# Graph attention over edges: order of the expansion, the edge MLP and the gathers

## What was changed

In the edge stage:

- GpSimd has one semaphore for each of the sixteen tiles of a buffer, and starts a gather only when the one three before it has landed; the products wait for the two tiles that they read.
- TensorE's expansion runs six quads ahead instead of five and stands behind the quad's sums.
- The MLP matmuls are spread: two in each quad instead of four in two quads of four, with the first half of a group one group earlier. The first score matmuls of the next group go into quad 0 instead of quad 1.
- The windows of query rows are four deep instead of two, and the loads are placed accordingly.
- The exponentials share the buffer of the forward maximum, with a wait on each side.

To make room in SBUF, some buffers get shorter lives: splitting the source indices into two digits (six VectorE operations on 128 x 784) moves from the preparation to the head of the experts' stage, and a bf16 copy of the identity matrix is made later. These parts are left out of the diff below.

```diff
...
         SW = 7 * H
-        NW = 2
+        NW = 4
         w1 = sb("w1", [P, D])
...
         gmx = sb("gmx", [P, EW])
-        ex = sb("ex", [P, EW])
+        ex = fmx
         exg = sb("exg", [EW, GT * H])
...
         idx_ready = sem("idx_ready")
-        rows_in = [[sem(f"rows_in{p}{q}", kept=K.kept) for q in range(NQ)] for p in range(2)]
+        rows_in = [[sem(f"rows_in{p}_{t}", kept=K.kept) for t in range(GT)] for p in range(2)]
         qw_in = [sem(f"qw_in{s}") for s in range(NW)]
...
                 load_windows(X, X)
-            for X in range(NW, NW + AHEAD):
-                sp.wait_ge(q_done, 2 * (X - NW + 1))
-                load_windows(X, X % NW)
-                if X - NW == 1:
-                    sp.wait_ge(slots_ready, 2)
-                    load_segments(1, 0)
-                    sp.wait_ge(hid_done, 4)
-                    load_ef(1, 0)
-                if X - NW == 3:
-                    sp.wait_ge(slots_ready, 4)
-                    load_segments(1, 1)
-                    sp.wait_ge(hid_done, 8)
-                    load_ef(1, 1)
+            sp.wait_ge(hid_done, 4)
+            load_ef(1, 0)
+            sp.wait_ge(hid_done, 8)
+            load_ef(1, 1)
+            for X in range(AHEAD + 1):
+                sp.wait_ge(q_done, 2 * (X + 1))
+                load_windows(X + NW, X % NW)
+                if X in (1, 3):
+                    sp.wait_ge(slots_ready, X + 1)
+                    load_segments(1, X // 2)
             sp.wait_ge(slots_ready, 6)
             load_segments(2, 0)
+            sp.wait_ge(hid_done, 12)
+            load_ef(2, 0)

...
                         Q = G * NQ + q
-                        X = Q + AHEAD + NW
-                        if there(X, NX):
-                            sp.wait_ge(q_done, 2 * (Q + AHEAD + 1))
-                            load_windows(X, (q + 1) % NW)
                         sp.wait_ge(row_ready, QT * (Q + 1))
                         store(Q, q % 2)
-                        if q in (1, 2) and there(G + 2, EG):
-                            sp.wait_ge(hid_done, 8 * (G + 1) + 4 * q)
-                            load_ef(G + 2, q - 1)
+                        if there(Q + AHEAD + 1, NX):
+                            sp.wait_ge(q_done, 2 * (Q + AHEAD + 2))
+                        if there(Q + AHEAD + 1 + NW, NX):
+                            load_windows(Q + AHEAD + 1 + NW, (q + AHEAD + 1) % NW)
+                        if q == 1 and there(G + 2, EG):
+                            sp.wait_ge(hid_done, 8 * (G + 2))
+                            load_ef(G + 2, 1)
+                        if q == 3 and there(G + 3, EG):
+                            sp.wait_ge(hid_done, 8 * (G + 2) + 4)
+                            load_ef(G + 3, 0)
                         if q in (1, 3) and there(G + 2 + q // 2, EG):
...
             pool.memset(qw[:], 0.0).then_inc(qw_zeroed, 1)
+
+            LAG = 3
+
+            def landed(it, p, t):
+
+                if t >= 0:
+                    pool.wait_ge(rows_in[p][t], 16 * (it + 1))
+                elif p:
+                    pool.wait_ge(rows_in[0][t], 16 * (it + 1))
+                else:
+                    wait(pool, rows_in[1][t], 16 * it)

...
                         wait(pool, vals_ready, (G - 2) * NQ + q + 1)
-                        pool.nop(nofuse=True)
                         for t in range(q * QT, (q + 1) * QT):
+                            landed(it, p, t - LAG)
+                            pool.nop(nofuse=True)
                             pool.indirect_dma_start(kv[p][:, t, :], None, K.kv_d,
                                                     bass.IndirectOffsetOnAxis(ap=idx[p][:, t:t + 1], axis=0)
-                                                    ).then_inc(rows_in[p][q], 16)
+                                                    ).then_inc(rows_in[p][t], 16)

...

-                if h == 0:
-                    dve.wait_ge(rows_in[pp][s], QT * 16 * (g + 1))
+                for t in (2 * h, 2 * h + 1):
+                    dve.wait_ge(rows_in[pp][s * QT + t], 16 * (g + 1))
                 dve.wait_ge(q_done, 2 * X + h + 1)
...
                 wait(dve, max_kept, 2 * G)
+                wait(dve, ex_turned, G)
                 dve.tensor_tensor_scan(fmx[:], neg[p][:, 0:EW], st[:], -BIG, ALU.add, ALU.max).then_inc(fmx_ready, 1)
...
                 wait(act, ex_turned, G)
+                act.wait_ge(max_kept, 2 * G + 2)
                 act.activation(ex[:], st[:], ACT.Exp).then_inc(ex_ready, 1)
...

-            for half in range(2):
+            for G, half in ((0, 0), (0, 1), (1, 0)):
                 for k in range(4):
-                    hidden(0, half, k)
+                    hidden(G, half, k)
             scores(0)
...
                             scores(G + 1)
+                        if there(G + 1 + q // 2, EG):
+                            for k in range(2):
+                                hidden(G + 1 + q // 2, 1 - q // 2, 2 * (q % 2) + k)
+                        if q == 0:
+                            if p == 0:
+                                mix_first(it)
+                            else:
+                                mix_second(it)
                         if q == NQ - 1 and not more:
...
                         for t in range(QT):
-                            if t % 2 == 0 and q < 2 and more:
-                                hidden(G + 1, q, t)
-                                hidden(G + 1, q, t + 1)
-                            if t == 0 and q == 0:
-                                if p == 0:
-                                    mix_first(it)
-                                else:
-                                    mix_second(it)
                             if t == 0:
...

-                pe.wait_ge(qw_in[s % NW], (QT + 1) * 16 * (2 * g + s // NW + 1))
+                pe.wait_ge(qw_in[s % NW], (QT + 1) * 16 * (NQ // NW * g + s // NW + 1))
                 pe.wait_ge(slots_ready, X + 1)
...
                 scores(0, half)
+            for k in range(4):
+                hidden(1, 0, k)
             for X in range(NQ):
...
             turn_exponents(0)
+            queries(NQ + 1, 1, 1)

...
                         Q = G * NQ + q
-                        X = Q + AHEAD
-                        if more and q == 1:
+                        X = Q + AHEAD + 1
+                        if more and q == 0:
                             scores(G + 1, 0)
                         if more and q == 2:
                             scores(G + 1, 1)
                         if more and q == 3:
                             query_scores(G + 1)
-                        if q == 3 and not more:
-                            mix_hidden(it, G)
-                        if more and q < 2:
-                            hidden(G + 1, q, 0)
-                            hidden(G + 1, q, 1)
-                        if there(X, NX):
-                            queries(X, (q + 1) % NQ, G + 1 if q < NQ - 1 else G + 2)
+                        if there(G + 1 + q // 2, EG):
+                            for k in range(2):
+                                hidden(G + 1 + q // 2, 1 - q // 2, 2 * (q % 2) + k)
                         if q == 0:
                             if p == 0:
                                 mix_query(it)
                             else:
                                 mix_hidden(it, G)
-                        pe.wait_ge(hot_ready, Q + 1)
-                        pe.wait_ge(vals_ready, Q + 1)
-                        pe.wait_ge(exv_ready, Q + 1)
-                        for t in range(QT):
-                            if t == 2 and more and q < 2:
-                                hidden(G + 1, q, 2)
-                                hidden(G + 1, q, 3)
-                            T = Q * QT + t
-                            wait(pe, row_ready, T - 1)
-                            pe.matmul(ps_o[t % 2][:, 0:RW], onehot[q % 2][:, t, :], vals[q % 2][:, t, :],
-                                      start=True, stop=True).then_inc(out_done, 1)
                         if q == 1:
                             if p == 0:
                                 mix_attend(it)
                             else:
                                 mix_out(it)
+                        if q == 3 and not more:
+                            mix_hidden(it, G)
+                        pe.wait_ge(hot_ready, Q + 1)
+                        pe.wait_ge(vals_ready, Q + 1)
+                        pe.wait_ge(exv_ready, Q + 1)
+                        for t in range(QT):
+                            T = Q * QT + t
+                            wait(pe, row_ready, T - 1)
+                            pe.matmul(ps_o[t % 2][:, 0:RW], onehot[q % 2][:, t, :], vals[q % 2][:, t, :],
+                                      start=True, stop=True).then_inc(out_done, 1)
+                        if there(X, NX):
+                            queries(X, (q + 2) % NQ, G + 1 if q < NQ - 2 else G + 2)
```

(39 more changed lines are left out.)

## What the kernel has to compute

```python
Q = (h @ Wq).reshape(n, H, HD)
K = (h @ Wk).reshape(n, H, HD)
V = (h @ Wv).reshape(n, H, HD)
score = jnp.einsum('ehd,ehd->eh', Q[dst], K[src]) / np.sqrt(HD)
score = score + jax.nn.relu(efeat @ W1 + b1) @ W2 + b2
m = jax.ops.segment_max(score, dst, num_segments=n)
ex = jnp.exp(score - m[dst])
denom = jax.ops.segment_sum(ex, dst, num_segments=n)
alpha = ex / denom[dst]
out = jax.ops.segment_sum(alpha[:, :, None] * V[src], dst, num_segments=n)
```

## Where the time went without the edit

| what | value |
|---|---|
| median of three runs | 3698.28 us (3698.0 to 3702.41) |
| profiled execution | 3691.27 us, span 3689.5 us |
| TensorE busy over the span | 2872.5 us (78%) |
| VectorE busy over the span | 2569.4 us (70%) |
| ScalarE busy over the span | 1239.1 us (34%) |
| GpSimd busy over the span | 1348.5 us (37%) |
| mean granted TensorE clock | 0.888 of full speed |

### One profiled run, no edit

How to read it: one execution, slowest core, us unless ns; L and a number is a source line. 1 busy time by engine, 2 the same in 40 slices (tenths; PEclk the granted TensorE clock), 3 DMA queues, 4 the chain that set the end, 5 groups by cost and what they waited for, 6 DMA issues and landing times. The chain is left out here.

```text
span 3689.5 us, 65436 instructions
## 1 busy us (share of the span) xinstructions
PE 2872.5 (78%) x19380; PEld 2062.8 (56%) x19380; DVE 2569.4 (70%) x4498; ACT 1239.1 (34%) x2823; POOL 1348.5 (37%) x1333
## 2 busy tenths in 40 slices
PE   0685999999999999968839995299999997972093
PEld 0342555555555555646626663169988997761052
DVE  6784877888787878866516655679899896753812
ACT  0221555555555555540101110145444453210010
POOL 2466566666666666622130703330000001212203
PEclk9997999999999999988859997599999998975596
DMA  3225899998898989931123321000000001001012
GB/s 127 57 61 155 235 250 262 260 256 253 255 265 247 258 247 263 255 105 37 48 54 109 102 69 41 20 8 11 10 11 11 11 10 29 22 25 20 15 52 59
DMA packets 249530, 422.89 MB, mean 115 GB/s; under 512 B 57865, under 2 KB 161689, under 8 KB 249250
## 3 DMA queue, kind: packets, MB, share of 16 engines
q0 software_dynamic: 89584, 230.84, 22.9%
q1 hardware_dynamic: 156448, 184.93, 16.9%
q10 hardware_dynamic: 3344, 5.11, 0.4%
HBM read 507.09 MB, written 150.66 MB: 178 GB/s over the span
## 5 line engine op out<-in xcount | busy, mean ns | idle before, releaser
L1038 POOL DMA_INDIRECT edge_kv<-scratch_kv,edge_idx x784 | 809.5, 1033 | 466.9 <-DVE edge_vals L1136 252.3
L1382 PE MATMUL edge_ps_o<-edge_vals,edge_onehot 128*128 128x264 f32 x1568 | 439.2, 403 | 9.3 <-issue 1.3
L2644 PE MATMUL msg_ps_o<-all_fp,msg_at 125*123 125x256 bf16 x3375 | 431.9, 276 | 15.3 <-ACT msg_at L2675 11.3
L1063 DVE TENSOR_TENSOR edge_prod<-edge_ps_q,edge_kv 128x512 f32<-128x512 f32 x392 | 261.0, 683 | 245.9 <-PE edge_ps_q L1298 233.0
L1248 ACT ACTIVATE edge_rows<-edge_ps_o 128x264 f32<-128x264 f32 x784 | 292.9, 392 | 310.3 <-PE edge_ps_o L1382 297.6
L2644 PEld LDWEIGHTS msg_ps_o<-all_fp,msg_at 125*123 125x123 bf16 x3375 | 369.4, 137 | 21.2 <-ACT msg_at L2675 13.6
L1382 PEld LDWEIGHTS edge_ps_o<-edge_vals,edge_onehot 128*128 128x128 f32 x1568 | 259.3, 190 | 171.3 <-ACT edge_rows L1248 119.4
L1176 ACT ACTIVATE edge_hid<-edge_ps_h,edge_b 128x512 f32<-128x512 f32 x392 | 248.0, 684 | 215.8 <-PE edge_ps_h L1267 215.8
L1298 PE MATMUL edge_ps_q<-edge_qw,edge_slots 128*128 128x256 bf16 x2352 | 308.0, 284 | 5.4 <-DMA edge_qw<-scratch_qc 5.2
L1298 PEld LDWEIGHTS edge_ps_q<-edge_qw,edge_slots 128*128 128x128 bf16 x2352 | 222.9, 101 | 131.2 <-issue 93.6
L2734 DVE TENSOR_TENSOR msg_lom<-all_colb,msg_lo_t 128x1500 bf16<-128x1500 bf16 (+1 forms) x180 | 268.6, 1492 | 22.4 <-DVE msg_qlow L2757 3.6
(11 more groups left out here) (497 smaller groups left out, 5196.5 us busy)
## 6 DMA issues: line engine op xcount, KB each, us to landing
edge_qw<-scratch_qc SPq DMA_DIRECT2D x980, 192.0 KB
scratch_part<-edge_rows SPq DMA_DIRECT2D x196, 396.0 KB
scratch_part<-edge_rows SPq DMA_DIRECT2D x196, 132.0 KB
edge_sgb<-scratch_seg SPq DMA_DIRECT2D x98, 256.0 KB, 4.8
edge_ef<-in_edge_t_dram SPq DMA_DIRECT2D x98, 256.0 KB, 4.2
ffn_w<-in_L_ffn_w_dram SPq DMA_DIRECT2D x18, 1024.0 KB, 8.1
edge_kv<-scratch_kv,edge_idx POOLq DMA_INDIRECT x784
scratch_kv<-tab_kvrow SPq DMA_DIRECT2D x25, 250.0 KB
```

Of the source, the lines that this page charges most:

```text
L1038: pool.indirect_dma_start(kv[p][:, t, :], None, K.kv_d, bass.IndirectOffsetOnAxis(ap=idx[p][:, t:t + 1], axis=0)).then_inc(rows_in[p][q], 16)
L1063: dve.tensor_tensor(prod[:, 2 * h:2 * h + 2, :], ps_q[h][:].rearrange("e (t d) -> e t d", t=2), kv[pp][:, s * QT + 2 * h:s * QT + 2 * h + ...
L1382: pe.matmul(ps_o[t % 2][:, 0:RW], onehot[q % 2][:, t, :], vals[q % 2][:, t, :], start=True, stop=True).then_inc(out_done, 1)
L2644: m = pe.matmul(ps_o[gl % 3][0:GR, 0:D], at[gl % 3][:, h, :], K.fp[:, h, k, :], start=h == 0 and k == 0, stop=h == NT - 1 and k == 2)
```

## Timing with the edit

Run time went up by 3.8%.

The changed kernel takes 3840.62 us (median of nine runs, 3821.39 to 3856.02) against 3698.14 us before (ten runs): a ratio of 1.038, interval 1.0357 to 1.0403, so 142 us slower. Nearly all of it lies in the edge stage: in the two profiled executions the stage's last sum is copied out of PSUM at 1793.6 us instead of 1636.4 us, 157 of the 163 us by which their spans (3852.7 and 3689.5 us) differ.

A forecast was written before the change was run, and what follows sets the result against it. TensorE was taken to bound the steady edge stage, busy 279.78 of 300 us. From 3698 us, 66 us less idle before the exponents' turning and 20 us taken back gave 3652 us, range 3600 to 3705.

The forecast's parts named there:

- the strongest way to be slower: Edge stage gathers, three in flight: if issue to landing takes over 4.85 us, gathers set the pace; 3763 us at 5.1 us.
- GpSimd's idle 325.2 us of 900 leaves room for waiting on landings: Edge stage, GpSimd: its idle 325.2 us of 900 was said to have room for waiting until earlier gathers land.
- a limit, 4.85 us from issue to landing: Edge stage gathers: one is needed every 1.62 us, so with three in flight, landing over 4.85 us sets the pace.
- the 5.1 us supposed for this case: Gathers taking 5.1 us to land: 1.70 us each, 6.8 us per quad, adding 65 us over 196 quads.
- Its idle time has nearly one place: Edge stage, TensorE: 47.9 us idle ahead of turning the exponents, 1.37 us per group; the reorder saves at most 66 us.
- The taking-back of "some 20 us": Edge stage: some 20 us lost, as four sums lack MLP work covering the copy freeing their banks, and transfers are near limit.
- Transfers are near their limit too: Edge stage: transfers take 58.0% plus 30.6% of the sixteen engines; a quad 4% shorter pushes that to 92%.
- The splitting of the source indices: Moving this splitting out of the preparation should be worth only a few us and was not counted.

## Looking back

### Why the prediction was wrong

It forecast 3652 us (3600 to 3705), and gave the cap on gathers (one starts only when the one three before it has landed) as the strongest way to be slower, at 3763 us. Measured were 3840.62 us, 1.038 times the kernel before. In what follows a quad is four tiles of 128 edges, the edge stage has 196 of them, and the figures "of 900" are from 600 to 1500 us, in the middle of that stage.

- **The main cause: only three gathers in flight.** With the wait for the gather three before taken out, and nothing else, the changed kernel took 3678.71 us, 162 us less; with four in flight 3679.57 us; and the cap alone put into the kernel before made it 3879.84 us. In the changed kernel 493 gathers started in 900 us, one per 1.83 us, so a round of three took 5.48 us. The kernel before started one per 900 / 557 = 1.62 us, which leaves a round 4.85 us.
- **The step that failed: "GpSimd's idle 325.2 us of 900 leaves room for waiting on landings".** Idle time of the issuing engine says nothing about how long a gather is under way. The prediction gave a limit, 4.85 us from issue to landing, but it had no landing time and treated the case as unlikely. The limit was also drawn too wide: the median landing, where the trace tells it, was 4.5 us, under it, and the cap still bound (VectorE's products of queries and keys waited 205.9 us of 900 for gathers). A round is the landing plus the time until GpSimd starts the next gather, 5.48 - 4.5 = 1.0 us; in the trace no gather started less than 0.75 us after the landing that it had to wait for. Landings also spread from 3.2 to 6.4 us while the wait is in order, so a late one can hold up all behind it; how much of the loss that is was not separated. By the number in flight (landing / interval) the changed kernel kept 4.5 / 1.83 = 2.5 on average; with four allowed or without a cap it was 5.3 / 1.60 = 3.3. With a round of 5.48 us instead of the 5.1 us supposed for this case, the price came out above the 3763 us.
- The Trainium skill, page "DMA: Bandwidth & Descriptors", section "Anatomy of one DMA — SWDGE (gpsimd) path", fits a DMA issued from GpSimd as about 2.0 us plus its bytes over 436 GB/s. By that page a 256 KB gather is estimated at 2.6 us, and three in flight would have been enough. The traces disagree beside this kernel's other transfers: 3.2 us was the shortest and 4.5 us the median, so the measurement decides.
- **"Its idle time has nearly one place", TensorE's wait ahead of the turning (transpose) of the exponents, and the reorder covers "nearly all" of it: right in kind, too large in size.** Without the cap that idle fell from 47.9 to 13.5 us in 35 groups of four quads, (1.37 - 0.39) x 48 = 47 us over the stage, where the prediction allowed 66 us at most. The products' wait for the expansion fell from 146.5 to 25.5 us of 900, but VectorE's maximum, which had waited for nothing, now waited 90.1 us for the scores.
- **The taking-back of "some 20 us" was mis-sized, and its reason was incomplete.** TensorE idled 71.3 us of 900 ahead of the quad's four sums instead of 4.8, which is (71.3 / 140.3 - 4.8 / 139.6) x 196 = 93 us. The prediction's reason was that the four sums no longer have MLP matmuls between them while ScalarE copies out the two PSUM banks that they are written to. In the kernel before, half of the quads had none between them either and ran through without that wait. New is that in every quad ScalarE now does two ReLUs of the edge MLP just ahead of the copies. This wait, and not the cap, is why the change without the cap gains only 16 us: with the quad's two MLP matmuls and their ReLUs moved between the second and third sum the idle was 0.1 us and the kernel took 3569.7 us.
- **A term that was missing: TensorE's work per quad is not fixed.** Its busy time per quad was 834.9 / 139.6 = 5.98 us before at a granted clock of 0.97, and 810.8 / 140.3 = 5.78 us at 1.00 without the cap, 39 us over 196 quads; the mean MLP matmul fell from 677 to 641 ns. The clock gives nearly all of this (estimate: 5.98 x 0.97 = 5.80 us). The balance of the reorder is then -47 - 39 + 93, about +7 us, and -7 us from the first score matmul's shorter wait (9.1 to 4.3 us in 35 groups): nothing, beside the 6.45 to 6.41 us per quad that the traces show.
- **"Transfers are near their limit too": wrong.** With the MLP matmuls between the sums and no cap, the transfers ran at 286 GB/s and a share of 0.97 from 900 to 1200 us, and from 600 to 1500 us none of the compute engines waited for one. The share of 0.89 before was no barrier.
- **The splitting of the source indices**, moved out of the preparation, was rightly taken as a few us: VectorE's work from 60 to 84 us fell from 21.73 to 18.13 us. No run shows what it is worth in the whole time.

Not separated: what the window depth of four and the expansion's sixth quad of lead each give, and whether TensorE's or ScalarE's order carries more of the last gain. The cap together with the MLP matmuls between the sums was not tried.

### What to carry to other kernels

A cap on transfers in flight is safe only if cap x interval exceeds the whole round: landing under the real load, plus the issuer's reaction, plus room for the spread. Take the landing time from a trace and add these before setting it; one more in flight here was the difference between some 160 us lost and none. And when work is moved to close one bubble, follow it on every engine that it uses: two MLP matmuls put ahead of the sums on TensorE also put two ReLUs ahead of the copies on ScalarE, and the two PSUM banks then came free too late.

### What the runs showed of the hardware

- From 600 to 1500 us TensorE's granted clock was 1.00 (the upper of its two levels, 2.4 GHz) in the new order with four gathers allowed or without a cap, busy 270 to 292 us in each 300. In the kernel before it was 0.97 to 0.98, busy 278 to 280 of 300; there it fell to 0.50 (the lower level, 1.2 GHz) for some microseconds 11 times, each time within 1 us of the end of an idle piece of 2.10 us ahead of the turning of the exponents. There were 17 such pieces, and 18 of 0.68 us, at which it never fell. One of the 11, the MLP matmuls (L1267) behind the idle piece and the next ones at full clock:

```profile
1205.61 0.47 PE L1305 MATMUL edge_ps_m<-all_ident,edge_ex 128*128 128x128 f32 x1 [2.10 <-ACT edge_ex L1187]
1206.18 2.08 PE L1267 MATMUL edge_ps_h<-edge_ef,edge_w 64*128 64x512 f32 x4
...
1211.74 1.13 PE L1267 MATMUL edge_ps_h<-edge_ef,edge_w 64*128 64x512 f32 x4
```

- Without the cap no idle piece of TensorE was longer than 1.58 us in those 900 us, and the clock never fell. That the idle pieces are the reason was not tested by a run, and the length of one piece is not all of it, as the changed kernel with its cap had falls beside pieces of 1.07 us. The old order with a cap of three, which waited 113.3 / 30 = 3.8 us per group ahead of the exponents, was granted 0.90 to 0.92.
- The median landing time of a 256 KB gather grew only from 4.5 us (2.5 in flight, some 227 GB/s in all) in the changed kernel to 5.5 us (5.5 / 1.45 = 3.8 in flight, 277 to 286 GB/s) without the cap and with the MLP matmuls between the sums.
- Matmul busy time misled as a floor: TensorE was busy 93% before, and yet the same work took 10% less time per quad (6.45 to 5.81 us). The Trainium skill, page "Perfetto Trace Analysis", section "Identifying the Most-Contended Engine", says that matmul busy time is no good measure of the distance to the roofline; these runs agree, with 5.98 us of busy time per quad before and 873.7 / 154.8 = 5.64 us in the fastest.
